# Four low-rank layers on one core: weights folded in three rounded passes, rank corrections applied to the low products, layer 3's table picked by one-hot, and a loop lag of two

## What was changed

- W1 and W2 arrive in four pieces each; both are split into a high and a low fp32r part, and `fold`, q1, u2 and u3 become three fp32r passes (`thrice`). G12's turns are spread between the folds and `first(0)`.
- The correction between the ranks leaves the weights: c12, c13, the bd12/bd13 products and the turns of a1 go; one float32 product of 128x128 by 128x128 per b (`low_turn`, with `tt`) applies it to the low values. The final float32 product per b becomes two fp32r ones (`ranks`), whose 64 rows are rounded by ACT (`v_round`) and subtracted by GpSimd (`v_rest`).
- Layer 3's table B3 comes in one transfer and is selected by a one-hot matrix (`sel3`); xt, c23 and x3 are new small products.
- In the loop, `second` and `ranks` follow `first` by two. Mask 2 reuses slot 0; masks 4 and 5 reuse the space of W1 and W2 (`SLOT`). Coefficients are loaded by SyncE; the biases are issued by GpSimd once W2 is in. `keep_busy` has 10 products, not 24.

The core of the diff; lines that only move or rename are left out.

```diff
-    groups = ([("g1", d) for d in range(C)] + [("p1", 0), ("x", 0), ("x", 1), ("a1", 0), ("a1", 1), ("p2", 0)]
-              + [("q1", 0), ("y", 0)] + [("g12", e) for e in range(C)] + [("u2", 0), ("x", 2), ("u3", 0), ("y", 1)])
+    assert S == P and R1 == 32 and R2 == 16 and R3 == 16 and B * R2 == P and L3 * R3 == P and 2 * RANK == P
+    XR = 2 * P + 2
+
+    groups = ([("g1", c) for c in range(C)] + [("p1", 0), ("g12", 0), ("x", 0), ("g12", 1), ("x", 1), ("g12", 2),
+              ("g12", 3), ("y", 0), ("u2", 0), ("p2", 0), ("q1", 0), ("x", 2), ("u3", 0), ("y", 1)])
...
+    SLOT = (0, 1, 0, 1, 2, 3, 0, 1)
...
+        g12t = [sb(f"g12t_{s}", [P, C, D], F32R) for s in ("hi", "lo")]
+        raw = [sb(f"m_raw{i}", [P, C, D]) for i in range(2)] + [w1_raw, w2_raw]
...
+        w2 = (w2, (e_hi_sb[1], e_lo_sb[1]))
...
+            def load_mask(b):
+                i = SLOT[b]
+                if turn_of[b]:
+                    was = max(m for m in range(b) if SLOT[m] == i)
+                    sp.wait_ge(e_lo[0], was + 1)
+                    sp.wait_ge(e_lo[1], was + 1)
+                elif i >= 2:
+                    sp.wait_ge(u3_ready, 1)
...
+            load_w(1, w1, w1_raw)
+            load_w(2, w2[0], w2_raw)
...
+            sp.dma_start(coeff_sb[:, :], coeff.partition_broadcast(P)).then_inc(coeff_in, 16)
...
             load_x(0)
+            sp.dma_start(i3_all[:, :], idx3.partition_broadcast(P)).then_inc(i3_in, 16)
+            sp.dma_start(b3_in[:, :, :, :], bm3.rearrange("l (p c) r -> p l c r", c=C)).then_inc(b3_arrived, 16)
             sp.wait_ge(idx_in, 48)
             for b in range(B):
...
+                pick_a2(b)
+                if b == 3:
+                    load_mask(1)
             load_x(1)
             for b in range(B):
...
+                pick_a1(b)
+                if b == 3:
+                    load_mask(2)
+            for b in range(B):
+                pick_p2(b)
             rows(0)
             rows(1)
...
+            load_mask(3)
+            load_mask(4)
+            load_mask(5)
             for b in range(B):
                 if b + 2 < B:
                     rows(b + 2)
                 if b + 6 < B:
-                    load_raw("m", b + 6)
-                if b == 1:
-                    load_x(3)
+                    load_mask(b + 6)
+                if b < 2:
+                    load_x(b + 2)
                 send(b)
...
-            pool.dma_start(coeff_sb[:, :], coeff.partition_broadcast(P)).then_inc(coeff_in, 16)
...
+            pool.wait_ge(w_in[2][C - 1], 16)
+            pool.dma_start(b2t[:, :], b2.rearrange("(p c) -> p c", c=C)).then_inc(b2t_in, 16)
+            pool.dma_start(b0_sb[:, :], b0.partition_broadcast(P)).then_inc(bias_in, 16)
+            pool.dma_start(b2_sb[:, :], b2.partition_broadcast(P)).then_inc(bias_in, 16)
+            w2_rest(2)
+            w2_rest(3)
...
-            pool.wait_ge(b3_arrived, 16 * B)
-            nc.gpsimd.tensor_copy(b3c[:, :, :, :], b3_in[:, :, :, :].rearrange("p b c r -> p c b r")).then_inc(b3_laid, 1)
-            pool.dma_start(b2_sb[:, :], b2.partition_broadcast(P)).then_inc(bias_in, 16)
+            e_rest(1, 0)
             e_rest(1, 1)
-            for b in range(2, B):
+            pool.wait_ge(a1_hi, 1)
+            nc.gpsimd.tensor_tensor(ust[:, :, RANK:RANK + R1].rearrange("p (c b) r -> p c b r", b=B),
+                                    a1_in[:, :, :, :].rearrange("p b c r -> p c b r"),
+                                    ust[:, :, 0:R1].bitcast(F32).rearrange("p (c b) r -> p c b r", b=B),
+                                    ALU.subtract).then_inc(a1_lo, 1)
+            v_rest(0)
+            e_rest(2, 0)
+            e_rest(2, 1)
+            v_rest(1)
+            for b in range(3, B):
                 e_rest(b, 0)
                 e_rest(b, 1)
+                v_rest(b - 1)
+            v_rest(B - 1)
...
-                    last = pe.matmul(ps_o[c % 2][:, :], g1t[:, d, c * P:(c + 1) * P], raw[1][:, d, :],
-                                     start=(d == 0), stop=(d == C - 1))
+                        pe.wait_ge(w2_hi, d + 1)
+                    pe.matmul(t[:, :], g1t[0][:, d, cols], w2[1][0][:, d, :], start=(d == 0), stop=False)
+                wait_taken(("g1", c))
+                for d in range(C):
+                    pe.matmul(t[:, :], g1t[1][:, d, cols], w2[1][0][:, d, :], start=False, stop=False)
+                for d in range(C):
+                    if c == 0:
+                        pe.wait_ge(w2_lo[d // 2], d % 2 + 1)
+                    last = pe.matmul(t[:, :], g1t[0][:, d, cols], w2[1][1][:, d, :], start=False, stop=(d == C - 1))
                 last.then_inc(g12_ready, 1)
+
+            def thrice(t, left, right, n):
+
+                for k, (i, j) in enumerate(((0, 0), (0, 1), (1, 0))):
+                    for d in range(n):
+                        last = pe.matmul(t, left[i](d), right[j](d), start=(k == 0 and d == 0), stop=(k == 2 and d == n - 1))
+                return last
...
             def q1_sum():
                 wait_taken(("p1", 0))
-                t = open_sum("q1")
-                for d in range(C):
-                    last = pe.matmul(t[:, :], p1t[:, d, :, :].rearrange("p g r -> p (g r)"), raw[1][:, d, :],
-                                     start=(d == 0), stop=(d == C - 1))
-                last.then_inc(sum_ready, 1)
-
...
+                pe.wait_ge(zeroed, 5)
+                thrice(ps_s[:, :], [lambda d, t=t: t[:, d, :, :].rearrange("p g r -> p (g r)") for t in p1t],
+                       [lambda d, t=t: t[:, d, :] for t in w2[1]], C).then_inc(q1_ready, 1)
+
+            def u2_sum():
+                pe.wait_ge(a2_hi, 1)
+                pe.wait_ge(a2_lo, 1)
+                thrice(ps_l[:, :], [lambda d, t=t: t[:, d, :, :].rearrange("p b r -> p (b r)") for t in a2c],
+                       [lambda d, t=t: t[:, d, :] for t in g1t], C).then_inc(u2_ready, 1)
+
+            def x2_sum():
+                pe.wait_ge(q1_rows[0], 1)
+                pe.wait_ge(q1_rows[1], 1)
+                thrice(ps_s[:, 0:P], [lambda d, t=t: t[:, d, :, :].rearrange("p g r -> p (g r)") for t in p1t],
+                       [lambda d, t=t: t[:, d, :, :].rearrange("p b r -> p (b r)") for t in a2c], C).then_inc(x2_ready, 1)
...
+                for e in range(C):
+                    last = pe.matmul(ps_s[:, 0:XR], b3w[:, e, :, :].rearrange("p l r -> p (l r)"), xr[:, e, :],
+                                     start=(e == 0), stop=(e == C - 1))
+                last.then_inc(xt_ready, 1)
+
+            def u3_sum():
+                pe.wait_ge(ss_done, 1)
+                pe.wait_ge(b3_hi, 1)
+                pe.wait_ge(b3_lo, 1)
                 for c in range(C):
...
+                    wait_taken(("g12", c))
+                thrice(ps_l[:, :], [lambda e, t=t: t[:, e, :, :].rearrange("p l r -> p (l r)") for t in b3c],
+                       [lambda e, t=t: t[:, e, :] for t in g12t], C).then_inc(u3_ready, 1)
...
+            def x3_sum():
                 pe.wait_ge(bd23_done, 1)
-                pe.wait_ge(u2t_done, 1)
-                pe.matmul(t[:, :], bd23[:, :], u2t[:, :], start=False, stop=True).then_inc(sum_ready, 1)
-
...
+                pe.wait_ge(ss_done, 1)
+                pe.matmul(ps_s[:, 0:P], xts[:, 0:P], sel3[:, :, :].rearrange("p b r -> p (b r)"), start=True, stop=False)
+                pe.matmul(ps_s[:, 0:P], ss[:, :], bd23[:, :], start=False, stop=True).then_inc(x3_ready, 1)
...
+            def low_turn(b):
+
+                pe.wait_ge(z_done, b + 1)
+                if b == 0:
+                    pe.wait_ge(tt1_done, 1)
+                    pe.wait_ge(tt3_done, 2)
+                if b >= 2:
+                    pe.wait_ge(l_done, b - 1)
+                pe.matmul(ps_s[:, b % 2 * S:(b % 2 + 1) * S], tt[:, b, :, :].rearrange("p h r -> p (h r)"),
+                          z_sb[b % 2][:, :], start=True, stop=True).then_inc(t_ready, 1)
...
-                pe.wait_ge(low_done, b + 1)
-                pe.wait_ge(rows_arrived[b % 2], 16 * 4 * (b // 2 + 1))
-                pe.matmul(ps_o[b % 2][:, :], low_sb[b % 2][:, :], vst[b % 2][:, :], start=False, stop=True)\
+
+            def ranks(b):
+
+                pe.wait_ge(l_done, b + 1)
+                pe.wait_ge(v_hi_done, b + 1)
+                pe.matmul(ps_o[b % 2][:, :], lw[b % 2][:, :], v_hi[b % 2], start=False, stop=False)
+                pe.wait_ge(v_lo_done, b + 1)
+                pe.matmul(ps_o[b % 2][:, :], lw[b % 2][0:RANK, :], v_lo[b % 2], start=False, stop=True)\
                     .then_inc(o_ready, 1)
 
             pe.wait_ge(ident_in, 16)
-            keep_busy(24)
-            for d in range(C):
-                g1_turn(d)
+            keep_busy(10)
+            for c in range(C):
+                g1_turn(c)
             pe.wait_ge(p1_arrived, 16)
             turn(("p1", 0), [p1_in[:, d::C] for d in range(C)])
-            for c in range(C):
-                fold(c)
```

(193 more changed lines are left out.)

534 lines of the change are left out of this document (285 added, 249 removed).

## The computation

```python
x = x + (x @ W0.T + b0 + x @ (2*mask[b] - 1) * coeff[b])          # one 512 x 512 mask for each b
x = x + (x @ W1.T + 0.5 * (x @ A1[i1[b]]) @ B1.T)                 # rank 32, 3 tables A1
x = x + (x @ W2.T + b2 + 2.0 * (x @ A2[i2[b]]) @ B2[i2[b]].T   # rank 16, 64 tables
x = x + (x @ B3[i3[b]].T) @ A3[i3[b]].T                           # rank 16, 8 tables
```

## Baseline

| what | value |
|---|---|
| time, median of 3 runs | 136.73 us (136.55 to 137.06) |
| the profiled execution's own time | 135.88 us |
| its span | 134.1 us |
| busy: PE, DVE, ACT, POOL | 111.2, 70.2, 46.6, 44.5 us |
| PE busy in 40 to 50 us | 1.84 us, granted clock 0.72 |
| PE busy in 95 to 103 us (in the loop) | 8.00 us, granted clock 1.00; DVE 7.58, POOL 5.54, ACT 4.32 |
| `b2_sb` transfer on the chain of waits | 43.53 to 47.33 us |
| one a1 piece with its index on SyncE's queue | about 1.09 us |

### One profiled run, no edit

The page is one execution under the profiler, slowest core; times in us unless marked ns, Lnnn a source line. Parts: engine busy times, 40 slices in busy tenths (PEclk is TensorE's granted clock), DMA queues, the critical chain, the costliest instruction groups (busy, mean ns, idle before and its releaser), DMA issues.

```text
span 134.1 us, 1715 instructions
## 1 busy us (share of the span) xinstructions
PE 111.2 (83%) x482; PEld 79.5 (59%) x482; DVE 70.2 (52%) x94; ACT 46.6 (35%) x80; POOL 44.5 (33%) x35
## 2 busy tenths in 40 slices
PE   2929799999970069989994989999999999999590
PEld 2918444454860044588543758787887878787460
DVE  0062608569550035140913774999989898242402
ACT  3002234755940010310109434355474535511200
POOL 5000710730301800000005842966666796600000
PEclk9995999999999658999999999999999999999998
DMA  2899992922513919990000002928720302012102
GB/s 83 200 336 355 386 268 59 344 68 60 178 33 90 361 45 324 363 384 24 2 0 0 5 0 58 353 61 310 260 99 0 117 0 80 38 27 98 78 0 78
DMA packets 12879, 18.86 MB, mean 141 GB/s; under 512 B 3750, under 2 KB 4902, under 8 KB 12870
## 3 DMA queue, kind: packets, MB, share of 16 engines
q1 hardware_dynamic: 12646, 18.23, 40.9%
q0 software_dynamic: 224, 0.53, 1.5%
HBM read 16.65 MB, written 2.10 MB: 140 GB/s over the span
## 4 chain that ended last, share of the span: by engine, by line
PE 54%; SPq 19%; issue 13%; DMA 4%; DVE 3%; ACT 3%; POOL 1%; DVEq 0%; ACTq 0%; POOLq 0%
PE ps_o L459 14%; PE ps_t L332 6%; SPq L206 5%; PE ps_o L463 5%; PE ps_a L427 5%; PE ps_a L428 5%; PE ps_a L431 5%; PE ps_s L389 3%; DMA b_sb<-in_L_cond_b_dram 3%; SPq L195 3%; PE ps_l L445 3%; PE ps_l L400 3%; SPq L239 2%; SPq L246 2%; SPq L241 2%
## 5 line engine op out<-in xcount | busy, mean ns | idle before, releaser
L286 POOL TENSOR_TENSOR e_lo<-raw,e_hi 128x1024 fp32r<-128x1024 f32 x14 | 37.1, 2654 | 40.3 <-ACT e_hi L550 40.2
L658 DVE SCALAR_TENSOR_TENSOR raw<-raw,coeff,w0t 128x1024 f32<-128x1024 int32 x16 | 30.0, 1904 | 0.0
L459 PE MATMUL ps_o<-g_hi,x1t 128*128 128x512 f32 x64 | 19.9, 392 | 0.0
L550 ACT ACTIVATE e_hi<-raw 128x1024 fp32r<-128x1024 f32 x16 | 16.8, 1056 | 4.3 <-issue 2.2
L367 PE MATMUL ps_o<-raw,g1t 128*128 128x512 f32 x32 | 14.0, 594 | 0.7 <-ACT p1t L562 0.7
L332 PE MATMUL ps_t<-ident,x 128*128 128x128 f32 x32 | 5.6, 302 | 10.0 <-DVE x L686 8.4
L427 PE MATMUL ps_a<-e_hi,xt_hi 128*128 128x512 f32 x32 | 13.9, 435 | 0.0
L686 DVE SCALAR_TENSOR_TENSOR x<-ps_a,xsum,b_sb 128x512 f32<-128x512 f32 x8 | 6.0, 751 | 14.7 <-DMA b_sb<-in_L_cond_b_dram 8.5
L332 PEld LDWEIGHTS ps_t<-ident,x 128*128 128x128 f32 x32 | 5.1, 205 | 13.2 <-DVE x L686 8.5
L543 ACT ACTIVATE x1t<-ps_t 128x512 fp32r<-128x512 f32 x8 | 4.8, 598 | 23.1 <-PE ps_t L332 23.1
L459 PEld LDWEIGHTS ps_o<-g_hi,x1t 128*128 128x128 f32 x64 | 11.5, 188 | 2.0
(11 more groups left out here) (96 smaller groups left out, 148.2 us busy)
## 6 DMA issues: line engine op xcount, KB each, us to landing
raw<-in_mask_Bx4096x_ik_dram SPq DMA_DIRECT2D x16, 512.0 KB, 4.8
raw<-in_L_cond_W_dram SPq DMA_DIRECT2D x4, 512.0 KB, 7.7
x_in<-in_x_dram SPq DMA_DIRECT2D x4, 512.0 KB, 7.1
out_dram<-out_sb SPq DMA_DIRECT2D x8, 256.0 KB, 2.1
w0t<-in_L_cond_W_dram SPq DMA_DIRECT2D x2, 512.0 KB, 8.9
b_sb<-in_L_cond_b_dram POOLq DMA_DIRECT2D x2, 256.0 KB, 4.8
a_in<-in_L_cond_lora_A_dram SPq DMA_DIRECT2D x8, 64.0 KB, 1.9
vst<-in_L_cond_lora_B_dram SPq DMA_DIRECT2D x16, 32.0 KB, 1.8
```

What stands on the lines that cost most here:

```text
L286: nc.gpsimd.tensor_tensor(e_lo_sb[b % 2][:, part, :], raw[raw_number["m", b] % RAW][:, part, :], e_hi_sb[b % 2][:, part, :].bitcast(F32), ...
L459: pe.matmul(ps_o[b % 2][:, :], xb[:, c, h, :], g12[g][:, c, :], start=(c == 0 and h == 0 and g == 0), stop=False)
L550: act.activation(e_hi_sb[b % 2][:, part, :], raw[raw_number["m", b] % RAW][:, part, :], ACT.Copy)\
L658: dve.scalar_tensor_tensor(raw[raw_number["m", b] % RAW][:, part, :], raw[i % RAW][:, part, :].bitcast(I32), coeff2[:, b:b + 1], w0t[:, pa ...
```

## Expected

TensorE was taken to set the end in prologue and loop. First(2) ends at 62 us, five rounds of some 8.1 bring first(7) to 102.5, 17 more give a 119.5 span, time 122; predicted 121.5 us, range 116.5 to 126.

## Measured

The kernel now needs 10.8% more time.

The kernel with the change takes 151.53 us (median of 4, 151.21 to 152.92) against 136.89 us before in the same session: ratio 1.108, 95% interval 1.0994 to 1.1166. It is 11% slower. The profiled execution has a span of 149.1 us, against 134.1.

The account below looks back on a forecast made before the run.

Parts of the forecast that it names:

- GpSimd has v_rest(0) ahead of e_rest(2): Prologue, GpSimd's list: 1.6 us, 1.3 for v_rest and 5.3 for two e_rest; first(2) ends about 8.7 us after low(0).
- low(0): Prologue, the rank product ahead of first(2): predicted to end at about 53 us, where before it was near 75.
- 0.3 + 0.3 + 0.6 + 1.06, then two e_rest of 2.65 and two passes, some 8.1 us: Loop: e_round waits behind low_round and x_round, which wait for first(b); some 8.1 us a round, first(7) at 102.5.
- A second term of the loop: Loop, GpSimd's e_rest: two counted at 2.65 us each within the round of some 8.1 us.
- the wait of 8.36 us for the bias: Prologue: TensorE loses 8.36 us to the bias that x1_take(0) needs; issued early, this wait vanishes.
- TensorE's own list: Prologue: TensorE's own work, with shorter folds and no a1 turns, brings the end of low(0) to about 48 us.
- the p2 pieces: Prologue: SyncE issues them last, at 1.09 us each; they hold low(0) until about 53 us.
- The four folds: Prologue, TensorE: the fold falls from 14.0 to 11 us with three fp32r passes.
- The tail: After first(7): low values, three second of 2.74 us, ranks and the store add 17 us.
- The other side: Slower, chance 0.03: masks, picked rows and GpSimd's subtraction stretch both parts, prologue waits add 8 us, rounds 9.5; 138 us.

## Review

### Why the prediction was wrong

**The main cause.** The change made the kernel 11% slower (151.53 us after 136.89) because of one place in GpSimd's list. In each round the new subtraction `v_rest(b - 1)` (the low part of the rows for the rank product) stands ahead of the two `e_rest(b + 1)` (the low part of layer 0's matrix) that the next `first` needs, and it waits for ScalarE's `v_round(b - 1)`, itself behind that engine's other roundings that follow the end of first(b). GpSimd was idle for 5.3 of a round's 12.7 us in that wait, then did 2.4 us of `v_rest` and 4.6 us of `e_rest` while TensorE waited. A round took 12.5 us after 7.75, +23.9 us in five rounds. With the same work and only `v_rest` moved behind `e_rest`, the kernel took 134.9 us, 16.6 less; with the order kept and `v_rest` cut to an eighth of its columns it took 145.06 us in one execution, 6.5 less. The place costs more than the work.

**The step that failed.** The prediction saw exactly this order once, ahead of first(2), and priced it there: "GpSimd has v_rest(0) ahead of e_rest(2)", 8.7 us from the end of low(0), the rank product just ahead, to the end of first(2). Measured: from 59.2 to 68.5 us, 9.3. But for the loop it added up "0.3 + 0.3 + 0.6 + 1.06, then two e_rest of 2.65 and two passes, some 8.1 us", with `v_rest` left out, as if `e_rest(b + 1)` could start at the first `e_hi`. It could not: the list of the loop has `v_rest(b - 1)` in between. With x_sum and the second e_round (1.65 us), `v_round` (0.6) and `v_rest` (2.4) the same sum gives 12.7. In five rounds the difference is 5 x 4.4 = 22 of the 30 us between the forecast of 121.5 and the time. A second term of the loop was put too low: what `e_rest` and VectorE's `e_build` (which makes layer 0's matrix) cost each other once nothing keeps them apart. The mean of 2.65 us for `e_rest`, 2.3 alone, holds a little of it; VectorE's side is not in the sum. With the order mended a round took 10.0 us, so that the 8.1 would still have been 1.9 short.

**The prologue.** That the wait of 8.36 us for the bias would vanish was right: it is gone, and that line moved alone took the kernel before from 137.23 to 126.36 us, one execution each. But low(0) ended at 59.2 us, not at 53. The forecast had TensorE's own list done by 48 us and the rest as a wait for the p2 pieces (rows of layer 2's table B2, loaded one by one). No such wait is in the trace: the last piece was issued at 45.4 us and such a piece takes 1.7 us to land, and TensorE came to their turn at 47.32 us straight from other work. What was mis-sized is TensorE's list. The four folds, put at 11 us, ran from 13.57 us to about 31.3: their 48 products took 14.7 us, the first 16 of them 0.45 us each and not 0.23, and a wait of 1.65 us for the low part of W2 and some short turns lie between. Why the first 16 were slow is not shown; the profile has a granted clock of 1.00 there.

**The tail** behind first(7) was put at 17 us and measured 18.0; it was 13.6 before. The lag of two leaves one more `second` behind the last `first`.

**The other side** was named at 3% and 138 us, with rounds of 9.5 us and GpSimd's extra subtraction in it as extra work. Its direction was the one that came. Its mechanism was the smaller part: `v_rest` cut to an eighth of its columns gave 6.5 us, moved behind `e_rest` it gave 16.6.

**What is behind the chain.** With the order mended the kernel is hardly faster than before (134.9 us, ratio 0.989, interval 0.9824 to 0.9957), though first(2) starts 19 us earlier than before. Rounds take 10.0 us, against 7.75, since `e_rest` and `e_build` now come up at the same time. In one round of 10.1 us two `e_rest` and two `e_build` ended one after the other, 6.8 us from the first start to the last end, with 2.5 us of turn and roundings ahead of them and 0.85 us of short VectorE work behind; two `e_build` took 6.46 us together, against 1.27 us each where `e_rest` is nearly gone and the round is 8.00 us. With one of ScalarE's `e_round` put ahead of `low_round` as well, so that one `e_rest` runs before `e_build` comes up, four executions took 127.85 to 133.79 us; why they spread stays open.

### What to carry to other kernels

When an operation is added to an engine's list, which that engine works off in order, ask for each round, not only for the first, what it waits for and who stands behind it: an engine that is idle 40% of the time can set the pace. Put work that needs late inputs and is itself needed late behind work that is needed next. If two engines slow each other, count their operations in the chain one after the other. And try the one moved line by itself: in this case the early bias alone gave 10.9 us, and was hidden in a long change that lost.

### What the runs showed of the hardware

`e_build` on VectorE (two inputs in SBUF, 128 x 1024) took 1.27 us alone and 2.8 to 3.4 us beside GpSimd's `e_rest`, with GpSimd's order changed; a GpSimd subtraction of 64 x 64 values that took 0.31 us at its shortest took 1.42 us when it began 0.03 us into an `e_build`, and ended 0.18 us behind it. Where two of each met, they ended in turn, with 1.09, 2.24 and 1.08 us between the ends. So one engine stands still while the other runs, in either direction, and the blocked time is inside the recorded length of its row. VectorE's short operations that read PSUM kept their length beside `e_rest` (`x_rest`, 0.69 us). The Trainium skill, "SBUF — State Buffer", section "SBUF: two separate sides", states this: a VectorE operation with two SBUF inputs and a GpSimd operation that reads SBUF take a shared pair of ports as an exclusive lock, for the whole instruction. By that page's rule the later one is blocked in full, and the traces agree: for the 64 x 64 case (1.42 us, of which 1.24 within `e_build`) and for the alternating ends. What I had not expected is that mending an order can cost: the chain that was removed had kept the two engines apart.

The granted clock of TensorE fell behind its waits: 0.81 on average from 93 to 105 us after the change, where 95 to 103 us of the kernel before, without a wait, had 1.00. From 94.7 to 97.4 us it was 0.50, the lower of its two levels (1.2 and 2.4 GHz), from 97.5 to 99 us 0.99, the higher. The twelve products of `second` that began at 94.73 us took 0.45 us each up to 97.4 and 0.24 behind it, 4.15 us in all, where they took 2.74 in the kernel before. That did not set the time, since the next `first` still waited for `e_lo`. What did was smaller: in three of the six `first` of the loop the last two products, behind the last wait, took 1.02 us and not 0.57, on the chain.
